# A graph network on one core: edge-table preparation moved into the first stage, with its two 101-partition transfers split in two

**Profiler page.** How to read it: one execution, slowest core, us unless ns; L and a number is a source line. 1 busy time by engine, 2 the same in 40 slices (tenths; PEclk the granted TensorE clock), 3 DMA queues, 4 the chain that set the end, 5 groups by cost and what they waited for, 6 DMA issues and landing times. The chain is left out here.

```text
span 6657.3 us, 100545 instructions
## 1 busy us (share of the span) xinstructions
PE 4353.9 (65%) x27162; PEld 2873.5 (43%) x27162; DVE 3353.0 (50%) x9626; ACT 981.8 (15%) x2167; POOL 4545.1 (68%) x3379
## 2 busy tenths in 40 slices
PE   6477888888778787555555555555555455269898
PEld 3244444444444365444544444444544444123232
DVE  5577677677677644322222222222222222269998
ACT  1011111111111143111111111111111111100000
POOL 0477777777777600888888888888888888454443
PEclk9999999898999855777776767676677666589999
DMA  4344444444444344878787778777777777688886
GB/s 178 80 117 121 116 117 117 117 117 117 117 119 117 104 147 142 171 156 160 155 162 155 157 153 157 158 158 157 157 158 158 155 157 152 177 296 303 297 300 236
DMA packets 695405, 1063.21 MB, mean 160 GB/s; under 512 B 143400, under 2 KB 500346, under 8 KB 692844
## 3 DMA queue, kind: packets, MB, share of 16 engines
q1 hardware_dynamic: 327204, 743.58, 35.5%
q0 software_dynamic: 313808, 281.85, 28.0%
q10 hardware_dynamic: 54338, 37.12, 1.8%
HBM read 818.30 MB, written 243.88 MB: 160 GB/s over the span
## 5 line engine op out<-in xcount | busy, mean ns | idle before, releaser
L1095 POOL DMA_INDIRECT r_tables<-e_sum,e_rows x1616 | 2553.7, 1580 | 543.2 <-issue 359.1
L506 POOL DMA_INDIRECT e_g<-h_table,e_src x1616 | 1589.0, 983 | 497.4 <-issue 476.3
L1137 PE MATMUL e_pM<-e_yw,e_oh 128*128 128x160 f32 x3232 | 887.1, 446 | 1489.1 <-DVE e_oh L1166 1487.4
L1137 PEld LDWEIGHTS e_pM<-e_yw,e_oh 128*128 128x128 f32 x3232 | 757.2, 297 | 1593.0 <-DVE e_oh L1166 1496.6
L96 DVE TENSOR_TENSOR e_pr<-e_pW,e_g 128x128 f32<-128x128 f32 (+1 forms) x4848 | 1054.2, 293 | 587.8 <-PE e_pW L585 393.3
L1179 DVE TENSOR_TENSOR e_cand<-e_sum,e_limit 128x32 f32<-128x32 f32 x404 | 78.1, 193 | 2010.4 <-ACT e_sum L1124 2010.3
L1147 PE MATMUL e_pE<-e_ms,e_same 128*128 128x168 f32 x3232 | 778.5, 405 | 3.4 <-ACT e_ms L1115 3.4
L585 PE MATMUL e_pW<-e_fc,e_hid 128*128 128x448 f32 x1616 | 763.5, 600 | 0.0
L1147 PEld LDWEIGHTS e_pE<-e_ms,e_same 128*128 128x128 f32 x3232 | 742.3, 277 | 3.7 <-ACT e_ms L1115 3.7
L1389 POOL TENSOR_TENSOR u_z<-u_rep,u_a 128x1344 f32<-128x1344 f32 x112 | 378.9, 3384 | 502.6 <-PE u_pU L1486 279.7
L1124 ACT ACTIVATE e_sum<-e_pE 128x672 f32<-128x672 f32 x404 | 295.0, 730 | 2428.6 <-DMA r_tables<-e_sum,e_rows 2425.1
(11 more groups left out here) (164 smaller groups left out, 3718.4 us busy)
## 6 DMA issues: line engine op xcount, KB each, us to landing
e_rel<-rel_row SPq DMA_DIRECT2D x202, 512.0 KB, 4.5
e_srow<-in_src_row SPq DMA_DIRECT2D x202, 512.0 KB, 10.6
e_attr<-in_attr_row SPq DMA_DIRECT2D x202, 500.0 KB
u_rep<-x_table SPq DMA_DIRECT2D x112, 672.0 KB
u_rep<-a_table SPq DMA_DIRECT2D x112, 672.0 KB
e_es<-in_es SPq DMA_DIRECT2D x202, 256.0 KB
u_rep<-x_table SPq DMA_DIRECT2D x112, 448.0 KB
t_table<-e_w ACTq DMA_DIRECT2D x404, 80.0 KB
```

Of the source, the lines that this page charges most:

```text
L506: nc.gpsimd.indirect_dma_start(G[:, 2 * k + g, t, :], None, scratch["H0"], bass.IndirectOffsetOnAxis(ap=src[:, k, tile:tile + 1], axis=0)) ...
L1095: nc.gpsimd.indirect_dma_start(scratch["R"], bass.IndirectOffsetOnAxis(ap=rows[:, 2 * k + g, t:t + 1], axis=0), SUM[:, 2 * k + g, t, 0:D], ...
L1137: last = nc.tensor.matmul(pM[g][:, t // 2, D * (t % 2):D * (t % 2) + D], OH[:, g, P * t:P * t + P], YW[:, k, g, :], start=True, stop=True)
```

**Old kernel.**

- median of 3 runs: 6628.08 us (6605.56 to 6639.46)
- profiled execution, its own time: 6659.06 us
- its span in the trace: 6657.3 us
- busy: PE, DVE, POOL, ACT: 4353.9, 3353.0, 4545.1, 981.8 us
- mean granted TensorE clock: 0.795

**Computes.**

```python
h = jnp.maximum(_layernorm(x, axis=-1), 0.0)
# first layer, per node
sc_s = s @ sc_ws * a * _inv(S_IN)
sc_v = jnp.einsum('nci,cd->ndi', v, sc_wv) * a[:, :, None] * _inv(V_IN)
h_s = s @ lin1_ws * a * _inv(S_IN)
h_v = jnp.einsum('nci,cd->ndi', v, lin1_wv) * a[:, :, None] * _inv(V_IN)
# per edge
w = jax.nn.silu(edge_scalars @ fc_w1 * _inv(R)) @ fc_w2 * _inv(FC_HID)
es, ev = h_s[edge_src], h_v[edge_src]
...
agg_s = jax.ops.segment_sum(mid_s, edge_dst, num_segments=n) * inv_nn
agg_v = jax.ops.segment_sum(mid_v, edge_dst, num_segments=n) * inv_nn
...
# then a second layer of the same kind over the same edges, with the direction reversed
agg = jax.ops.segment_sum(msgs, row, num_segments=N)
...
```

**Change tried.** The function `windows` is gone. Its loads are issued by `input_nodes`, the ones of `dst` ahead of the larger part of `x`, that of `attr` behind it. Its VectorE operations are woven into the first of the seven iterations, one group after each of the seven tiles; the counting matmul follows the last tile, and the flag comes at the end of the stage. The load of `dst_row` and the store to `rel_row`, each of 101 partitions before, are each issued as one of 96 and one of 5 partitions. In the diff the removed body of `windows`, is cut, as is the removed helper `link`.

```diff
--- before.py
+++ after.py
@@ -176,6 +169,21 @@
         ws = sb("n1_ws", [S, 96 + S])
         wv = sb("n1_wv", [96, 192])
         zero = sb("n1_zero", [P, 4 * TROW])
+        dst = sb("w_dst", [P, GROUPS, GT], I32)
+        base = sb("w_base", [P, GROUPS], I32)
+        low = sb("w_low", [P, GROUPS, GT])
+        high = sb("w_high", [P, GROUPS, GT])
+        up = sb("w_up", [P, GROUPS])
+        good = sb("w_good", [P, 1])
+        rising = sb("w_rising", [P, 1])
+        ones = sb("w_ones", [P, P])
+        rdst = sb("w_rdst", [101, GT, GT * P], I32)
+        rrel = sb("w_rrel", [101, GT, GT * P])
+        pB = ctx.enter_context(nc.psum_tensor("w_pB", [P, 1], FP32))
+        dst_in, rel_out, attr_in = sem("w_dst_in"), sem("w_rel_out"), sem("w_attr_in")
+        links, first_set = sem("w_links"), sem("w_first_set")
+        rel_ready, rrel_ready, delta_ready = sem("w_rel_ready"), sem("w_rrel_ready"), sem("w_delta_ready")
+        good_ready, bad_ready, bad_set = sem("w_good_ready"), sem("w_bad_ready"), sem("w_bad_set")
         pT = [ctx.enter_context(nc.psum_tensor(f"n1_pT{k}", [P, 2, P], FP32)) for k in range(2)]
         pO = [ctx.enter_context(nc.psum_tensor(f"n1_pO{k}", [P, 352], FP32)) for k in range(2)]
         x0_in, x_in, a_in, w_in = sem("n1_x0_in"), sem("n1_x_in"), sem("n1_a_in"), sem("n1_w_in")
@@ -191,7 +199,10 @@
         def _(sp):
             x = io["x"].rearrange("(p t) d -> p t d", t=TILES)
             sp.dma_start(X[:, 0:NSUB, :], x[:, 0:NSUB, :]).then_inc(x0_in, 16)
-            sp.dma_start(X[:, NSUB:TILES, :], x[:, NSUB:TILES, :]).then_inc(x_in, 16)
+            sp.dma_start(dst[:, :, :], io["dst_lane"].rearrange("p (g t) -> p g t", t=GT)).then_inc(dst_in, 16)
+            sp.dma_start(base[:, :], io["dst_first"].to_broadcast([P, GROUPS])).then_inc(dst_in, 16)
+            for a0, a1 in ((0, 96), (96, 101)):
+                sp.dma_start(rdst[a0:a1, :, :], io["dst_row"].rearrange("(a b) (c e) -> a (b c) e", b=2, c=2)[a0:a1, :, :]).then_inc(dst_in, 16)
             sp.dma_start(a[:, :], io["node_attr"].rearrange("(p t) o -> p (t o)", t=TILES)).then_inc(a_in, 16)
             sp.dma_start(ws[:, 0:96], io["sc_ws"]).then_inc(w_in, 16)
             sp.dma_start(ws[:, 96:160], io["lin1_ws"]).then_inc(w_in, 16)
@@ -201,11 +212,20 @@
                 sp.dma_start(wv[V * k:V * k + V, V * k:V * k + V], io["lin1_wv"]).then_inc(w_in, 16)
                 sp.dma_start(wv[V * k:V * k + V, 96 + V * k:96 + V * k + V], io["sc_wv"]).then_inc(w_in, 16)
 
+            sp.dma_start(X[:, NSUB:TILES, :], x[:, NSUB:TILES, :]).then_inc(x_in, 16)
+            sp.dma_start(attr[:, :, :].rearrange("p t c -> p (t c)"), io["attr_lane"]).then_inc(attr_in, 16)
+            sp.wait_ge(rrel_ready, 1)
+            for a0, a1 in ((0, 96), (96, 101)):
+                sp.dma_start(scratch["rel_row"].rearrange("(a b) e -> a (b e)", b=2)[a0:a1, :],
+                             rrel[a0:a1, :, :].rearrange("a g e -> a (g e)")).then_inc(rel_out, 16)
+
             def rows(i):
                 sp.wait_ge(h0_ready, i * NSUB + NSUB)
                 sp.dma_start(h0_rows[:, bass.ds(i * NSUB, NSUB), :], H0[:, :, :]).then_inc(h0_out, 16)
 
             iterate(sp, NIT, rows)
+            sp.wait_ge(rel_out, 32)
+            sp.wait_ge(attr_in, 16)
             sp.wait_ge(h0_out, 16 * NIT)
 
         @blk.gpsimd
@@ -277,6 +297,8 @@
                                  stop=True).then_inc(o_done, 1)
 
             iterate(pe, NIT, lambda i: weave([(transpose, i, 0, True), (products, i, 1, True)]))
+            pe.wait_ge(good_ready, 1)
+            nc.tensor.matmul(pB[:, :], ones[:, :], good[:, :], start=True, stop=True).then_inc(bad_ready, 1)
 
         @blk.vector
         def _(dve):
@@ -324,7 +346,44 @@
                                         ALU.mult).then_inc(h0_ready, 1)
 
             def body(i, more=True):
-                weave([(tile, i, 0, True), (norm_step, i + 1, 0, more)])
+                weave([(tile, i, 0, True), (norm_step, i + 1, 0, more), (lambda i, u: window(u), i, 0, isinstance(i, int) and i == 0)])
+
+            def window(u):
+
+                if u == 0:
+                    starts = base[:, :].unsqueeze(2).to_broadcast([P, GROUPS, GT])
+                    dve.wait_ge(dst_in, 64)
+                    nc.vector.memset(ones[:, :], 1.0)
+                    nc.vector.tensor_tensor(rel[:, :, :], dst[:, :, :], starts, ALU.subtract).then_inc(rel_ready, 1)
+                elif u == 1:
+                    nc.vector.tensor_tensor(rrel[:, :, :], rdst[:, :, :], rdst[:, :, 0:1].to_broadcast([101, GT, GT * P]),
+                                            ALU.subtract).then_inc(rrel_ready, 1)
+                    nc.vector.memset(delta[:, 0:1], 0.0).then_inc(first_set, 1)
+                    nc.vector.tensor_tensor(delta[:, 1:GROUPS], base[:, 1:GROUPS], base[:, 0:GROUPS - 1],
+                                            ALU.subtract).then_inc(delta_ready, 1)
+                elif u == 2:
+                    dve.wait_ge(first_set, 1)
+                    dve.wait_ge(delta_ready, 1)
+                    nc.vector.tensor_scalar(up[:, :], delta[:, :], 0.0, None, ALU.is_ge).then_inc(links, 1)
+                    dve.wait_ge(links, 1)
+                    nc.vector.tensor_reduce(rising[:, :], up[:, :], AX.X, ALU.add).then_inc(links, 1)
+                    dve.wait_ge(rel_ready, 1)
+                    nc.vector.tensor_scalar(low[:, :, :], rel[:, :, :], 0.0, None, ALU.is_ge).then_inc(links, 1)
+                elif u == 3:
+                    nc.vector.tensor_scalar(high[:, :, :], rel[:, :, :], float(REACH - 1), None, ALU.is_le).then_inc(links, 1)
+                elif u == 4:
+                    dve.wait_ge(links, 4)
+                    nc.vector.tensor_tensor(low[:, :, :], low[:, :, :], high[:, :, :], ALU.mult).then_inc(links, 1)
+                    dve.wait_ge(links, 5)
+                    nc.vector.tensor_scalar(high[:, :, :], dst[:, :, :], float(NPAD), None, ALU.is_ge).then_inc(links, 1)
+                elif u == 5:
+                    dve.wait_ge(links, 6)
+                    nc.vector.tensor_tensor(low[:, :, :], low[:, :, :], high[:, :, :], ALU.max).then_inc(links, 1)
+                else:
+                    dve.wait_ge(links, 7)
+                    nc.vector.tensor_reduce(good[:, :], low[:, :, :], AX.XY, ALU.add).then_inc(links, 1)
+                    dve.wait_ge(links, 8)
+                    nc.vector.tensor_tensor(good[:, :], good[:, :], rising[:, :], ALU.add).then_inc(good_ready, 1)
 
             for step in range(NSUB):
                 norm_step(0, step)
@@ -337,76 +396,9 @@
             with dve.Fori(1, NIT - 1) as i:
                 body(i)
             body(NIT - 1, False)
-
-
-def windows(nc, io, scratch, BAD, rel, delta, attr):
...
             dve.wait_ge(bad_ready, 1)
-            nc.vector.tensor_scalar(BAD[:, :], pB[0:1, :], -1.0, float(EPAD + P * GROUPS), ALU.mult, ALU.add)
-
-        @blk.tensor
-        def _(pe):
-            pe.wait_ge(good_ready, 1)
-            nc.tensor.matmul(pB[:, :], ones[:, :], good[:, :], start=True, stop=True).then_inc(bad_ready, 1)
+            nc.vector.tensor_scalar(BAD[:, :], pB[0:1, :], -1.0, float(EPAD + P * GROUPS), ALU.mult, ALU.add).then_inc(bad_set, 1)
+            dve.wait_ge(bad_set, 1)
 
 
 def messages_by_window(nc, io, scratch, BAD, rel, delta, attr):
@@ -1736,12 +1728,11 @@
         RES = keep.enter_context(nc.sbuf_tensor("residual_kept", [P, TILES, D], FP32))
         BAD = keep.enter_context(nc.sbuf_tensor("bad_kept", [1, 1], I32))
         SC = until_middle.enter_context(nc.sbuf_tensor("sc_kept", [P, TILES, 192], FP32))
-        input_nodes(nc, io, scratch, SC)
         with ExitStack() as until_windows:
             rel = until_windows.enter_context(nc.sbuf_tensor("rel_kept", [P, GROUPS, GT], FP32))
             delta = until_windows.enter_context(nc.sbuf_tensor("delta_kept", [P, GROUPS], FP32))
             attr = until_windows.enter_context(nc.sbuf_tensor("attr_kept", [P, GROUPS * GT, 4], FP32))
-            windows(nc, io, scratch, BAD, rel, delta, attr)
+            input_nodes(nc, io, scratch, SC, BAD, rel, delta, attr)
             messages_by_window(nc, io, scratch, BAD, rel[:, :, :].rearrange("p g t -> p (g t)"), delta, attr)
         general_edges(nc, io, scratch, BAD, second=False)
         middle_nodes(nc, io, scratch, SC, RES)
```

More of the change, by code:

```diff
@@ L142, in store_block @@
                      rows[V * c:V * c + V, b * BLOCK:b * BLOCK + BLOCK]).then_inc(stored, 16)
[L145 to L149, removed]
 def identity(nc, pool, out, ready):
@@ L157, in identity, with input_nodes @@
                             pattern=[[-1, P]], channel_multiplier=1).then_inc(ready, 1)
-def input_nodes(nc, io, scratch, SC):
+def input_nodes(nc, io, scratch, SC, BAD, rel, delta, attr):
     with ExitStack() as ctx:
@@ L339, in _ @@
             body(NIT - 1, False)
-def windows(nc, io, scratch, BAD, rel, delta, attr):
[L346 to L402, removed]
```

(6 more changed lines are left out.)

**Outcome.** Run time went down by 1.1%.

The changed kernel takes 6550.78 us (median of 4 runs, 6525.69 to 6562.22) against 6624.32 us for the kernel before (median of 4). The ratio is 0.9885, 95% interval 0.9847 to 0.9924, so 50 to 101 us are gone; the profiled execution took 6549.09 us, its span is 6547.3 us.

The account below looks back on a forecast made before the run. Transfers, not an engine, were taken to bound the kernel where the change acts. Removing 79.5 us and paying back 14.5 us (12, 1 and 1.5) saves 65 us: 6628 - 65 = 6563 us, range 6532 to 6600 us.

Parts of the forecast that it names:

- The removed stage: Separate edge-table stage, from first load to first message work: its 79.5 us vanish, 14.5 us come back, 65 us saved.
- VectorE work exposed: First iteration of the first stage: of 14.5 us of VectorE work moved in, 12 us lengthen the time.
- The later load of the rest of x: First stage: the rest of x, loaded behind 1.8 MB of tables, adds some 1 us.
- The flag and its matmul at the end: End of the first stage: the count's matmul and the flag add 1.5 us.
- Both now lie under the work of the first stage anyway.: Load and store of 101 partitions: both now run under the first stage's work; no size given.
- The way to the other side: Message stage: without TensorE's 60 us rest its clock falls, adding up to 140 us, 6703 us; slower by over 0.5%: 0.03.

**Why the prediction was right.**

The main cause of the outcome is the rate of two transfers of 101 partitions, the load of `dst_row` and the store to `rel_row`. Each holds 808 KB and ran, wherever it ran alone, at about 27 GB/s, and the separate stage that prepared the edge tables waited for one after the other. Cut into 96 and 5 partitions, with nothing else changed, they let the message stage, the first edge pass, begin 52.9 us earlier and the kernel took 0.9909 of its time (0.9878 to 0.9940). The move into the first stage alone, with whole transfers, let it begin only 4.7 us earlier and gave 0.9974 (0.9946 to 1.0001). Both together give 65.8 us and 0.9885 (0.9847 to 0.9924): the move is worth 12.9 us once the transfers are fast. That is read from the start times; the intervals of the two ratios overlap.

- **The removed stage, 79.5 us, less what comes back, 14.5 us, so 65 us saved.** Right: the messages begin 65.8 us earlier, and 6550.8 us was measured where 6563 us, in a range of 6532 to 6600 us, was said.
- **VectorE work exposed, 12 us of 14.5 us.** Right within 2 us: the first iteration takes 28.1 instead of 17.9 us, 10.3 us more. The reason given for it, that 7 us of each iteration are free and that TensorE waits on VectorE, fits the kernel before badly: there VectorE is idle for 5.1 of the 17.9 us, waiting for TensorE's products, and TensorE waits for VectorE for 2.1 us. Only with the table work in the iteration does TensorE wait for its result buffers, 8.9 us in all.
- **The later load of the rest of x, 1 us.** Too small: VectorE waits 6.57 us for it, and the first tile is taken up 3.5 us later. The term counted the 1.8 MB of tables ahead of the load and not its issue: it is issued behind 14 others, where it was behind one before, at 7.98 us instead of 1.20 us. From issue to landing it takes 13.3 us, against 11.6 us with this load put back ahead of the tables, so the later issue is the larger part.
- **The flag and its matmul at the end, 1.5 us.** Too large: the flag is written at 152.47 us, before the last store of the stage is issued. The three terms came out at 10.3, 3.5 and nearly 0 us instead of 12, 1 and 1.5; that their sum, 13.8 us, lies so near 14.5 us is luck.
- **"Both now lie under the work of the first stage anyway."** This sentence on the two transfers was the weak one: it treats the split and the move as two ways to the same end. With the transfers whole under the first stage, loads issued behind them came so late that the first tile was taken up 35.0 us later, and a store behind the slow store held VectorE for another 27.8 us. Overlap did not hide the slow transfers from what shared their queue. The kernel had both parts, so the sum did not suffer.
- **The way to the other side, a lower TensorE clock in the message stage for want of the rest ahead of it.** It did not come: from the stage's beginning to the next one's, it took 2108.6 us before and 2102.1 us after. Its granted clock was 0.93 in the first 777 us and in the 1000 us behind them, where it had been 0.92 and 0.90.
- **The rest of the difference.** The two profiled spans are 110 us apart, and 30.1 us of it lie in the middle stage, between the two edge passes. Its clock was 0.59 instead of 0.50, a mixture of the levels 1.2 and 2.4 GHz instead of 1.2 GHz alone. In one execution each of six kernels that have this stage unchanged its length went from 254.3 us at 0.67 to 310.9 us at 0.50, in no order that follows when the message stage began. Why the clock differs stays open. The median difference of 73.5 us holds the 65.8 us inside its interval of 50 to 101 us; whether anything else of the change is in it stays open.

Why 101 is slow is shown in part. During the slow store of the kernel before, the DMA engines are busy 0.06 of their time, one sixteenth, at 27 GB/s (the last two numbers of this window; the one before them is the granted clock):

```profile
190.00:214.00 24.00, 0.59 (x2) 0.50 (x2) 7.54 (x7) 0.00 (x0) 0.00 (x0) 1.00 0.06 27
```

With the two transfers cut at 48 and 53 partitions instead, the part of 53 ran at the same rate and share, and the wait for the load was 28.3 us against 10.1 us with 96 and 5; no slow stretch belongs to the parts of 96 and 48, and stored as 96 and 5 the table was out within 6 us of its issue. The Trainium skill gives the rule, in "DMA: Bandwidth & Descriptors", section "Why a DMA increments its semaphore by 16 and not by 1": a DMA runs on the largest number of engines, at most 16, that divides the size of the slowest dimension on both of its sides, so 96 partitions get 16 and 127 get 1. The traces agree: 101 and 53 have no divisor up to 16 but 1, and both show the rate of one engine. How the part of 5 is spread no run here shows, and none tries a count with a divisor between 1 and 16. The Trainium skill says in "DMA: Bandwidth & Descriptors", section "Queues, rings and completion order", that each engine consumes its descriptors in ring order; with the whole load ahead of it a load of 24.5 KB took 45.0 us to land, against 9.2 us with the split, which fits.

**What to carry to other kernels.**

Look for transfers whose partition count has no large divisor up to 16, as 101 and 53, and issue the largest multiple of 16 and the remainder by themselves, as 96 and 5 here: the mark in the trace is a stretch at about 27 GB/s with a DMA share of 0.06. Do this before moving such a transfer under other work: here, moved whole, it delayed the loads and the store that were issued behind it on its queue, and the move gave nothing that could be measured. Where single executions differ by tens of microseconds, compare the start times of stages in the traces and set aside stages whose granted clock differs.

**What the runs showed of the hardware.**

A slow transfer can hold up the issue behind it too: with the preparation moved and the transfers left whole the load issued after it took 13.39 us to issue, against 0.36 us in the same place behind the split one, and in the kernel before 11.00 us. Not every slow transfer does: behind the part of 53 partitions the next load took 0.36 us to issue. What makes the difference no run here shows. The granted clock of one and the same stage came out between 0.50 and 0.67 in six executions, and its length went with it, over 56.6 us; that is nearly as much as the change itself is worth.
